# A fused twelve-layer decoder: stages that begin inside their predecessors, an fp8 linear layer woven into alibi attention, and position attention's maxima carried by DMA

### What is the reference?

```python
def _L1_xattn_ref(q, k, v, gamma):            # position attention, k = v = ctx_2048
    B, Dq, Lq = q.shape                       # 64 sequences, 64 tokens, 256 wide
    h, dq = 8, Dq // 8
    qh, kh, vh = q.reshape(B, h, dq, Lq), k.reshape(B, h, dq, -1), v.reshape(B, h, dq, -1)
    qk = jnp.einsum('bhdq,bhdl->bhql', qh, kh) / sqrt(dq)
    sm = jax.nn.softmax(qk, axis=-1)          # a row maximum is subtracted first
    return gamma * jnp.einsum('bhql,bhdl->bhdq', sm, vh).reshape(B, Dq, Lq)

def _L2_ffn_ref(x, weight, bias):             # fp8 linear
    xs = jnp.maximum(jnp.max(jnp.abs(x)), EPS)            # over the whole of x
    ws = jnp.maximum(jnp.max(jnp.abs(weight)), EPS)
    y = jnp.einsum('bsk,nk->bsn', to_fp8(x / xs), to_fp8(weight / ws)) * (xs * ws)
    return y.astype(jnp.bfloat16) + bias
```

### What does the change do?

1. `walk` replaces the stage-after-stage loop. For eight of the eleven stages, the stage's first steps (at most ten) are issued at named steps of the stage before. Instead of the common wait, each engine's first use of x waits for that tile's `x_new`, and the first use of each PSUM bank waits for the old stage's last reader of that bank (`leaves`, `enter`). The stage's set-up is issued ahead of its first step. Some stages use other banks than before, and work memory is taken from the other end so that two neighbours fit beside each other.
2. `Fp8Linear` gets ticks and runs in one program with `AlibiAttention`, whose phases come seven ticks later. Its scaling and its last step move from DVE to ACT.
3. In position attention the K stacks hold ones in rows 96 to 127. The maxima, once turned, are moved by three DMAs into rows 96 to 98 of the Q stack, so that one matmul over 128 rows gives the score less its maximum; the matmul with the selection matrix is gone. Maxima are reduced two groups at a time. Scores start at tick 10 of the step, not 6, and the output follows a step later. The stacks are filled by POOL in the first steps.
4. Reciprocals, buffers and waits that go with this are moved.

```diff
+def run_tick(eng, NT, per, entries, n):
+    m, tick = divmod(n, per)
+    for at, piece in entries:
+        t = m - at // per
+        if at % per == tick and 0 <= t < NT:
+            piece(eng, Tile(t), t % 2)
...
+    def enter(self, pe, *banks):
+        for bank in banks:
+            if bank in self.held:
+                pe.wait_ge(*self.held[bank])
...
 class PositionAttention
-    STEP, SCORES_FROM = 16, 6
+    STEP, SCORES_FROM, TURN_AT = 16, 10, 4
...
+    def fill_pool(self, pool, t, s):
+        if t.index < self.STACK_BUFFERS:
+            pool.memset(self.kq[0][t.index][:].bitcast(F32), self.TWO_ONES)
+            pool.memset(self.kq[1][t.index][:].bitcast(F32), 0.0).then_inc(self.zeroed.sem, 1)
...
     def max_dve(self, dve, t, s):
-        for g in range(self.HEADS):
-            dve.wait_ge(self.made.sem, self.made.at(t, g + 1))
+        for i in range(8):
+            yield
+            dve.wait_ge(self.made.sem, self.made.at(t, i + 1))
...
-            v.tensor_reduce(self.mx[s][:, :, g:g + 1], self.bM[g % 2].rearrange("p (h c) -> p h c", h=DH), AX.X, ALU.max, negate=True).then_inc(self.maxed.sem, 1)
+            v.tensor_reduce(self.mx[s][:, :, 2 * i:2 * i + 2].rearrange("p h g -> p g h"), self.bM[i % 2].rearrange("p g (h c) -> p g h c", h=DH),
+                            AX.X, ALU.max, negate=True).then_inc(self.maxed.sem, 1)
...
+    def move_max_sp(self, sp, t, s):
+        sp.wait_ge(self.m_copied.sem, self.m_copied.all(t))
+        for j in range(3):
+            sp.dma_start(self.stack(1, t)[self.ROWS + j:self.ROWS + j + 1, :, :],
+                         self.mT[s][32 * j:32 * j + self.HEADS, :]).then_inc(self.m_moved.sem(t), 16)
...
     def score(self, pe, t, s, n):
         if n == 0:
-            pe.wait_ge(self.m_copied.sem, self.m_copied.all(t))
+            pe.wait_ge(self.m_moved.sem(t), self.m_moved.all(t))
...
         for l in range(DH):
-            out = self.bE[n % 2][:, l * D:(l + 1) * D]
-            self.nc.tensor.matmul(out, k[:, h, l * P:(l + 1) * P], q[:, h, :], start=True, stop=False)
-            last = self.nc.tensor.matmul(out, self.sel[:, h, :], self.mT[s][:], start=False, stop=True)
+            last = self.nc.tensor.matmul(self.bE[self.slot(t, n) % 2][:, l * D:(l + 1) * D], k[rows, h, l * P:(l + 1) * P], q[rows, h, :], start=True, stop=True)
...
-            "sp": [(2, self.stack_sp), (1, self.parts_sp), (0, self.source_sp)],
+            "sp": [(2, self.stack_sp), (4, self.move_max_sp), (1, self.parts_sp), (0, self.source_sp)],
...
 class AlibiAttention
-    FIRST, TURN, SCORES = 1, 3, 15
-    EXPS, PROBS, WEIGH, TURN_Y, OUT, TAIL = 17, (19, 22), (20, 24), (23, 25, 27, 28), (26, 27, 29, 30), 31
+    TURN_X, FIRST, TURN, SCORES = 7, 8, 3, 22
+    EXPS, PROBS, WEIGH, TURN_Y, OUT, TAIL = 24, (26, 29), (27, 31), (30, 32, 34, 35), (33, 34, 36, 37), 38
...
-    (alone, (CausalAttention,), 8), (alone, (ChannelAttention,), 1), (alone, (IntegerFFN,), 25), (alone, (SharedHeadAttention,), 21),
-    (alone, (PositionAttention,), 5), (alone, (QuantisedFFN,), 32), (together, (CumulativeAttention, DecayedAttention), 32),
-    (alone, (Fp8Linear,), 2), (alone, (AlibiAttention,), 65), (alone, (ContextAttention,), 40, 24), (alone, (BitLinearFFN,), 16),
+    (alone, (CausalAttention,), 8, 8, None),
+    (alone, (ChannelAttention,), 1, 1, (130, 133, 134, 135, 136, 137, 138, 139, 140, 141)),
+    (alone, (IntegerFFN,), 25, 25, (33, 34, 35)),
+    (alone, (SharedHeadAttention,), 21, 21, (33, 33, 34, 34, 34, 35, 35)),
+    (alone, (PositionAttention,), 5, 5, (20, 24, 28, 37)),
+    (alone, (QuantisedFFN,), 32, 32, (36, 37)),
+    (together, (CumulativeAttention, DecayedAttention), 32, 32, (33, 33, 33, 34, 34, 34, 35, 35, 35)),
+    (together, (Fp8Linear, AlibiAttention), 65.5, 65.5, None),
+    (alone, (ContextAttention,), 40, 23.75, None),
+    (alone, (BitLinearFFN,), 16, 16, (266, 271, 276, 281)),
...
+        def walk(eng, name):
+            done = [0] * len(SECTIONS)
+            for k in range(len(SECTIONS)):
+                starts = SECTIONS[k + 1][4] if k + 1 < len(SECTIONS) else None
+                if done[k] == 0:
+                    begin(eng, name, k)
+                for n in range(done[k], lengths[k]):
+                    for at in starts or ():
+                        if at == n:
+                            if done[k + 1] == 0:
+                                begin(eng, name, k + 1)
+                            step(eng, name, k + 1, done[k + 1])
+                            done[k + 1] += 1
+                    step(eng, name, k, n)
```

More of the change, by code:

```diff
@@ L42, in all, with end @@
         return self.at(t, self.per)
+    def end(self, i, k=None):
+        return self.sem, self.at(Tile(i), self.per if k is None else k)
 class Transfers:
@@ L150, with groups, run_step, length @@
 DONE = object()
[L153 to L181, removed]
+def groups(phases):
+    return [p if isinstance(p, list) else [p] for p in phases]
+def run_step(eng, NT, phases, m):
+    for group in groups(phases):
+        woven = [phase(eng, Tile(m - lag), (m - lag) % 2) for lag, phase in group if 0 <= m - lag < NT]
+        while any(woven):
+            woven = [w for w in woven if w is not None and next(w, DONE) is not DONE]
+def run_tick(eng, NT, per, entries, n):
[4 more added lines that the diff above has]
+            piece(eng, Tile(t), t % 2)
+def length(NT, per, programs):
+    lags = [lag for phases in programs.values() for group in groups(phases) for lag, _ in group]
+    return (NT + max(lags) // per - 1) * per + max(lags) % per + 1 if per else NT + max(lags)
 class Stage:
@@ L197, in __init__ @@
         self.work = work
-        self.xT = [work(f"xT{s}", [P, DH, P]) for s in (0, 1)]
+        self.xT = [work(f"xT{s}", [P, DH, P]) for s in (0, 1)] if "xT_ready" not in self.unused else []
         self.r = [work(f"residual{s}", [P, D]) for s in (0, 1)]
@@ L581, in __init__, with leaves @@
         self.SCALE = D ** -0.5
+    def leaves(self):
+        end = self.NT - 1
+        scored = {bank: self.exped.end(end - 1 + bank // 3) for bank in (1, 2, 3, 4)}
+        return {**scored, 5: self.summed.end(end - 1, 1), 6: self.summed.end(end, 1)}
     def setup_pool(self, pool):
@@ L720, in p0_pe @@
         for c in range(self.CH):
-            if begun(t - 1):
+            if first(t):
+                self.enter(pe, 1 + c)
+            else:
                 pe.wait_ge(self.hidden.sem, self.hidden.at(t - 1, c + 1))
@@ L750, in p2_pe @@
         pe.wait_ge(self.hidden.sem, self.hidden.all(t))
-        if begun(t - 1):
+        if first(t):
+            self.enter(pe, 7)
+        else:
             pe.wait_ge(self.summed.sem, self.summed.at(t - 1, 1))
@@ L812, in turn_pe @@
         self.wait_x(pe, t)
+        if first(t):
+            self.enter(pe, 0)
         if begun(t - 1):
@@ L860, in score_pe @@
         pe.wait_ge(self.q_ready.sem, self.q_ready.all(t))
-        if begun(t - 1):
+        if first(t):
+            self.enter(pe, 3)
+        else:
             pe.wait_ge(self.exped.sem, self.exped.all(t - 1))
@@ L892, in turn_probs_pe @@
         pe.wait_ge(self.p_ready.sem, self.p_ready.all(t))
-        if begun(t - 1):
+        if first(t):
+            self.enter(pe, 4)
+        else:
             pe.wait_ge(self.p_copied.sem, self.p_copied.all(t - 1))
@@ L905, in weigh_pe @@
         pe.wait_ge(self.p_copied.sem, self.p_copied.all(t))
-        if begun(t - 1):
+        if first(t):
+            self.enter(pe, 5)
+        else:
             pe.wait_ge(self.oT_ready.sem, self.oT_ready.all(t - 1))
@@ L1104, in split_max_dve, with slot, turn_slot, slot_free @@
         v.tensor_copy(m3(2), self.m2[:]).then_inc(self.m_split.sem, 1)
+    def slot(self, t, n):
+        return (self.HEADS + 1) * t.index + n + (1 if n >= self.TURN_SLOT else 0)
+    def turn_slot(self, t):
+        return (self.HEADS + 1) * (t.index - 1) + self.TURN_SLOT
+    def slot_free(self, eng, slot):
+        t, n = divmod(slot - 2, self.HEADS + 1)
+        if slot < 2 or (n == self.TURN_SLOT and t + 1 >= self.NT):
+            return
+        if n == self.TURN_SLOT:
+            eng.wait_ge(self.m_copied.sem, self.m_copied.all(Tile(t + 1)))
+        else:
+            eng.wait_ge(self.exped.sem, self.exped.at(Tile(t), n + 1 - (1 if n > self.TURN_SLOT else 0)))
     def turn_max_pe(self, pe, t, s):
-        for _ in range(4):
+        for _ in range(self.TURN_AT):
             yield
+        if first(t):
+            self.enter(pe, 4, 5)
         pe.wait_ge(self.m_split.sem, self.m_split.all(t))
-        if begun(t - 1):
-            pe.wait_ge(self.m_copied.sem, self.m_copied.all(t - 1))
-        turned = self.bN[:].bitcast(BF16)
+        self.slot_free(pe, self.turn_slot(t))
+        turned = self.bE[self.turn_slot(t) % 2].bitcast(BF16)
         for h in range(DH):
@@ L1349, in __init__, with leaves @@
         self.ternary = p.once("dequantised", 6)
+    def leaves(self):
+        end = self.NT - 1
```

(33 more changed lines are left out.)

372 lines of the change are left out of this document (228 added, 144 removed).

### What does the profiler show before the change?

How to read it: one execution, slowest core, us unless ns; L and a number is a source line. 1 busy time by engine, 2 the same in 40 slices (tenths; PEclk the granted TensorE clock), 3 DMA queues, 4 the chain that set the end, 5 groups by cost and what they waited for, 6 DMA issues and landing times.

```text
span 5090.2 us, 89514 instructions
## 1 busy us (share of the span) xinstructions
PE 4538.3 (89%) x33622; PEld 3195.2 (63%) x33669; DVE 3297.4 (65%) x6372; ACT 2040.4 (40%) x4326; POOL 1518.0 (30%) x3018
## 2 busy tenths in 40 slices
PE   8988997899997988888379999999997999999788
PEld 6766886566665667776246666666664666666455
DVE  5657236677776757878755555555554666666798
ACT  4544113354553433333135445455542434334222
POOL 1111005333321223333234344334432322222122
PEclk9999998899998999999589999999998999999999
DMA  1012000333320000000100000000001000000000
GB/s 42 2 51 61 1 6 31 79 78 75 77 57 32 1 8 8 7 8 7 67 30 1 1 1 1 1 1 1 1 1 56 9 7 9 8 8 6 5 14 16
DMA packets 114779, 111.54 MB, mean 22 GB/s; under 512 B 20848, under 2 KB 107056, under 8 KB 109872
## 3 DMA queue, kind: packets, MB, share of 16 engines
q1 hardware_dynamic: 114352, 105.82, 8.0%
HBM read 89.00 MB, written 16.78 MB: 21 GB/s over the span
## 4 chain that ended last, share of the span: by engine, by line
PE 50%; DVE 19%; issue 15%; POOL 9%; DMA 4%; ACT 3%; SPq 2%; POOLq 0%; DVEq 0%; ACTq 0%
PE banks L2246 13%; PE banks L2489 4%; PE banks L727 4%; POOL factors L2696 3%; PE banks L1761 3%; DMA stack<-parts_x 3%; PE banks L2312 2%; PE banks L1172 2%; PE banks L754 2%; DVE neg_max L1085 1%; PE banks L1671 1%; PE banks L2410 1%; POOL rstd L265 1%; PE banks L2338 1%; PE banks L499 1%
## 5 line engine op out<-in xcount | busy, mean ns | idle before, releaser
L263 POOL TENSOR_TENSOR var_eps<-mean_var,ln_eps 128x1 f32<-128x1 f32 x384 | 83.1, 216 | 1635.5 <-DVE mean_var L259 1091.3
L1085 DVE TENSOR_REDUCE neg_max<-banks 128x2 f32<-128x512 f32 x512 | 343.4, 682 | 191.4 <-PE banks L1075 184.8
L1202 ACT ACTIVATE exps<-banks 128x512 f32<-128x512 f32 x512 | 304.7, 597 | 309.1 <-PE banks L1156 292.3
L2300 DVE TENSOR_TENSOR q_normed<-banks,factors 128x512 f32<-128x512 f32 x256 | 176.4, 689 | 230.5 <-POOL factors L2290 230.5
L2267 ACT ACTIVATE squares<-banks 128x512 f32<-128x512 f32 x256 | 153.1, 598 | 411.6 <-PE banks L2246 411.6
L2290 POOL TENSOR_TENSOR factors<-mean_squares,minus_half 128x4 f32<-128x4 f32 x256 | 258.0, 1008 | 21.6 <-POOL mean_squares L2286 0.5
L2672 ACT ACTIVATE squares<-q_normed 128x512 f32<-128x512 f32 x160 | 100.8, 630 | 396.0 <-DVE q_normed L2662 396.0
L1075 PE MATMUL banks<-stack,stack 128*128 128x256 bf16 x1024 | 202.6, 281 | 63.3 <-DMA stack<-parts_x 57.7
L1761 PEld LDWEIGHTS banks<-yT,w_swiglu 128*128 128x128 f32 x2048 | 238.5, 193 | 30.2 <-issue 29.9
L1761 PE MATMUL banks<-yT,w_swiglu 128*128 128x128 f32 x2048 | 247.4, 277 | 8.5 <-DVE hidden L1785 8.5
L1155 PE MATMUL banks<-stack,stack 128*128 128x256 bf16 x1024 | 253.1, 274 | 1.6 <-ACT exps L1202 1.2
(11 more groups left out here) (381 smaller groups left out, 11140.0 us busy)
## 6 DMA issues: line engine op xcount, KB each, us to landing
contextT<-in_ctxT SPq DMA_DIRECT2D x96, 128.0 KB, 2.5
parts_context<-parts SPq DMA_DIRECT2D x96, 64.0 KB, 2.0
parts_x<-parts SPq DMA_DIRECT2D x96, 64.0 KB, 2.0
stack<-parts_context SPq DMA_DIRECT2D x32, 192.0 KB
stack<-parts_x SPq DMA_DIRECT2D x32, 192.0 KB
x_all<-in_x SPq DMA_DIRECT2D x1, 4096.0 KB, 14.1
context<-in_ctx SPq DMA_DIRECT2D x64, 64.0 KB, 2.2
context<-in_ctx SPq DMA_DIRECT2D x32, 128.0 KB, 2.3
```

The lines of the kernel that those rows point to most:

```text
L1085: v.tensor_reduce(self.mx[s][:, :, g:g + 1], self.bM[g % 2].rearrange("p (h c) -> p h c", h=DH), AX.X, ALU.max, negate=True).then_inc(self ...
L1202: self.nc.scalar.activation(self.e[n % 8][:], self.bE[n % 2].rearrange("p (l c) -> p l c", l=DH), ACT.Exp, scale=self.TOK ** -0.5).then_in ...
```

### How long did it take before?

| | us |
|---|---|
| median of 3 runs | 5090.28 (5087.83 to 5091.72) |
| profiled execution | 5091.97, span 5090.2 |
| PE busy in the span | 4538.3 (89%) |
| DVE busy | 3297.4 (65%) |
| ACT busy | 2040.4 (40%) |
| POOL busy | 1518.0 (30%) |

### Faster or slower?

The edit saved 3.4% of the run time.

The changed kernel takes 4918.53 us (4916.59 to 4919.97) against 5089.17 us for the kernel before: ratio 0.9664, 95% interval 0.9647 to 0.9681, or 171 us less. The forecast was 4820 us with a range of 4740 to 4900 us, so the direction was right and the size was not: about 270 us were forecast and 171 us came. The stages that begin early are seven, as the start steps in the diff show, and not eight.

A forecast was written before the change was run, and what follows sets the result against it. Three kinds of place, each bound differently: TensorE inside position attention, the fp8 stage alone at half clock, and gaps at stage boundaries. 95 + 75 + 120 - 20 = 270 us less, so about 4820 us, range 4740 to 4900.

The forecast's parts named there:

- 120 us less 20 us for queue order: At stage boundaries: early starts save about 120 us; queues holding two stages' instructions in fixed order give back perhaps 20 us.
- 40 us for 34 us without TensorE: Position attention's start: nearly all of 34 us without TensorE work can hide under shared-head attention; estimated gain 40 us.
- 25 us for two waits of 12 and 7 us: BitLinear's start: a gap of 12 us ahead of its first transposes, behind another of 7; estimated gain 25 us.
- 95 us were forecast: Inside position attention: removing the selection matmuls from nearly full TensorE saves 3 us for each of 32 tiles.
- 75 us were forecast: Fp8 stage merged into alibi attention: its separate time goes, less what remains or is added; about 75 us saved.
- 118 less 15, 14 and 10: Fp8 stage's 118 us, less 15 for the maximum over x, 14 for its matmuls, 10 for seven ticks of delay.
- The way to the other side: Position attention: scores wait 10 us for maxima moves behind stack transfers, 32 times, giving about 5140 us; slower 0.04.

### Why the prediction had the sign right and the size wrong

The change took 171 us off a kernel of 5089 us where about 270 were forecast. Kernels that add one part at a time give each part's share: with the fp8 layer merged into alibi attention alone the kernel took 5036.6 us (52.8 us less), with position attention's new program added 4961.1 us (75.5 us more off), and with the early starts added 4918.5 us (42.5 us more off). The forecasts for these were 75, 95 and 100 us. The main cause of the measured gain is thus position attention's new program, which drops the 32 selection matmuls of each tile in a stage that TensorE bounds; then comes the fp8 stage taken off the path, then the gaps between stages that the early starts hide. That within the new program it is the dropped matmuls that gain is read from the trace; no run dropped them alone. The main miss, 57.5 of the missing 99 us, is that the early starts gave back most of what they hid.

**The early starts: 120 us less 20 us for queue order were forecast, 42.5 us came.** This is the step that failed: a boundary's gain was taken as its whole gap or more (40 us for 34 us without TensorE, 25 us for two waits of 12 and 7 us), with nothing for what the moved work costs the tiles of the stage before, and the 20 us for fixed queue order were a guess with no row behind it. Comparing the kernel without early starts with the changed one, from tile 20 of one stage to tile 16 of the next (to tile 11 of shared-head attention, before it is disturbed), the gains are 3.7 us (channel), 5.2 us (integer FFN), 2.3 us (shared-head), 12.3 us (quantised FFN), 10.7 us (cumulative) and 4.6 us (BitLinear). For position attention it is 4.5 us: 23.7 us gained behind tile 20 of shared-head attention, 19.2 us lost in the nine tiles ahead of it. The forecast had 40 us there and 25 us at BitLinear.

At position attention the gap of 34 us without TensorE did vanish, and its first output came 56.6 us after the end of shared-head attention instead of 99.6 us. But part of the work for it was issued among shared-head attention's tiles: 32 us of fills and splits on GpSimd, and its first reductions on VectorE. From its first output to its last, shared-head attention took 123.4 us instead of 85.1 us, so 43 us were won and 38 us lost. The trace puts the loss at three kinds of place.

- Four tiles, 15.9 us in all: VectorE's last instruction of the tile, otherwise 0.4 to 0.8 us, lasted 6.15, 4.09, 3.60 and 4.28 us. Each time GpSimd was filling buffers, and the instruction ended 0.15 us after the last fill.
- Two tiles, 4.5 us each: GpSimd made the tile's reciprocal root, which the next tile needs, only behind its fills and splits. The input of one was there at 824.56 us.
- The last tile but one, 9.3 us: its sum stood in VectorE's queue behind eight reductions for position attention, which lasted 9.40 us:

```profile
878.17 9.40 DVE L1167 TENSOR_REDUCE neg_max<-banks 128x4 f32<-128x1024 f32 x8
```

The page "TensorE: Matmul & The Clock Gate" of the Trainium skill, under "Architectural detail: the array is 16× 32×32, not 1× 128×128", calls the queues of ScalarE and VectorE strict FIFO, and GpSimd's strict FIFO for each of its cores. The trace agrees: that reciprocal root's first instruction started only at 829.19 us, behind 9.3 us of fills and splits.

Putting 28.7 us more of fills there, with a wait between them, lengthened the stage by another 24.2 us and the kernel by 23.5 us, which shows the price of GpSimd's queue. No run took the fills away, so the share of VectorE's long instructions rests on the trace. GpSimd's busy share before the change, 47 of 112 us, looks like room, and in a stage whose tiles go round through that engine it is little.

At BitLinear the set-up of the weights is VectorE's, and context attention's last tiles need VectorE as well. VectorE's timeline in the changed kernel, where the set-up now stands inside context attention (start, length, instruction, idle time before it):

```profile
4550.90 0.42 DVE L288 TENSOR_SCALAR x_all<-residual,mean_var,rstd 128x256 f32<-128x256 f32 x1 [0.45 <-POOL rstd L284]
4551.24 2.27 DVE L1628 TENSOR_REDUCE row_sums<-w_fc 128x1 f32<-128x2048 f32 x1
...
4562.57 2.35 DVE L1635 SCALAR_TENSOR_TENSOR w_proj<-w_proj,threshold,negative 128x2048 f32<-128x2048 f32 x1
...
4575.18 1.22 DVE L2938 TENSOR_TENSOR scores<-banks,mask 128x1024 f32<-128x1024 f32 x1 [6.41 <-PE banks L2930]
```

TensorE's timeline shows what held context attention's tiles up. BitLinear's first transposes wait 12.00 us for this set-up and the tile behind it, after a first wait of 4.66 us for the row sums, and context attention's products (L3004) start directly behind them:

```profile
4568.82 0.69 PE L1672 MATMUL banks<-ident,x_clipped 128*128 128x128 f32 x2 [12.00 <-DVE x_clipped L1655]
4569.44 2.08 PE L3004 MATMUL banks<-probsT,v 64*128 64x256 f32 x8
```

The gap kept its shape and moved. With no early start TensorE was busy for 1.25 of the 18.1 us between the stages; in the changed kernel it is busy for 6.74 of 19 us inside context attention, near half clock in both cases (0.56 and 0.50):

```profile
4617.90:4636.00 18.10, 1.25 (x4) 0.79 (x4) 15.61 (x21) 0.00 (x0) 1.12 (x5) 0.56 0.00 1
```

```profile
4556.00:4575.00 19.00, 6.74 (x76) 5.46 (x76) 10.40 (x16) 1.57 (x5) 0.76 (x2) 0.50 0.00 1
```

Context attention's last two tiles took 39.1 and 19.9 us instead of 14.5 and 13.7, and BitLinear's first tile came 18.3 us after context attention's end instead of 53.6: 31 us lost and 35 us won. That VectorE's set-up, with TensorE's fixed order, is what stretches those tiles is read from the trace; no run took it away.

**Position attention: 95 us were forecast, 75.5 us came.** The bound was named rightly. TensorE limits the stage, the 32 selection matmuls a tile were worth 3.5 us, and VectorE stayed below. The step that failed is the size: I took 3.0 us a tile and 2.3 us came, because the change gives the turned maxima a turn in the two banks of the scores, where they had a bank of their own. TensorE waits there in each tile for ScalarE's copy. With the turn, the copy and the move left out, a tile took 16.09 us instead of 16.99, which is 3.2 us less than before the change and so close to the 3.0 forecast; about 0.8 of these 0.9 us lie ahead of the matmul that waits for the copy. The term that was missed is, as far as the trace and the program show, a shared bank: the diff gives one pair of banks two uses. No run gave the turn its own bank back.

Two terms that the forecast did not have nearly cancel against what is left. The program delivers its output a step later, so with the merge in place and without early starts the stage's first output came 99.6 us after the stage before, not 85.8 us, 14 us lost. And the last three tiles followed one another 21 us faster. With 66 us from the other 28 distances between tiles, that makes the 73 us by which the stage itself became shorter.

**The merge: 75 us were forecast, 52.8 us came.** The forecast's own terms, 118 less 15, 14 and 10, give 79 us, of which 75 were taken. The start of the stage went as forecast: alibi attention's first output came 96.6 us earlier against the end of the stage before, where 118 less 15 and 10 gave 93. The tiles did not: from first output to last, alibi attention took 44.8 us longer, where 14 were forecast. The added TensorE work was nearly that, 0.57 us a tile, 18 us in all. The missing term is a wait of 1.12 us in each of alibi attention's steps, in which the fp8 transposes come directly behind four others in the same bank and TensorE stands until ScalarE has copied that bank out. With the fp8 transposes and their rounding moved behind a projection, on TensorE and on VectorE, the same work ran without the wait: 38.98 us a tile instead of 40.32, and 4875.7 us for the kernel. Moving the transposes and the fp8 product on TensorE alone made the kernel 7.5 us slower than the change; in its trace VectorE stands longer at the rounding.

**The way to the other side** was that the moves of the maxima would stand behind stack transfers of 10 us in each tile. It did not happen: in the steady part of position attention no wait on a DMA is among those that TensorE has, and the tiles are 2.3 us shorter. At the stage's start TensorE did wait three times for such a move, 8.2 us in all.

### What carries over to other kernels?

Work that is moved ahead into the stage before is not hidden until the engine that runs it has been shown to be off that stage's loop from tile to tile. Read which engine the last wait of a tile names, not the busy share, and charge work put on such an engine nearly in full: here 28.7 us cost 24.2 us. Look also at whether instructions of another engine last longer beside the moved work, and count TensorE's and VectorE's queues as well: an instruction of the new stage that waits for its input holds up the old stage's work behind it. Where several steps share a PSUM bank, put independent work of that same engine between two users of the bank, and keep the order of the pieces the same on every engine that takes part. When an interleaving adds more than its own work to a step, look in the trace for the wait; here it was worth 43 us of 4919.

### What did the runs show of the hardware?

While GpSimd filled buffers, one fill directly behind the other (1.80 us for 128x2048 f32), a VectorE instruction that otherwise took 0.4 to 0.8 us (L288, 128x256 f32 from on-chip memory to on-chip memory) lasted until just behind the last fill, four times of four: 6.15 us beside fills that ended at 807.75 us, then 4.09, 3.60 and 4.28 us. Beside fills with a semaphore wait between them it took 1.63 to 2.54 us and ended just behind the first of them. No run varied the fills alone, so the link rests on these eight coincidences.

Reducing two groups in one VectorE instruction took 1217 ns for 1024 columns, where two instructions of 512 took 682 ns each: 147 ns less for the same data. The order of a few pieces on VectorE, with the same work, made most of the difference between 4926.0 and 4875.7 us; the first of these two kernels also had the fp8 product last in its tick on TensorE.
